# Expert rows in padded groups of 512, one load per choice and group, and a reordered z stage

### What is the reference?

```python
def reference(x, src, dst, ...):
    ...
    x = x + _L0_gnn_ref(_layernorm(x), ...)
    x = x + _L0_ffn_ref(_layernorm(x)[None], ...)[0]   # 4 experts, 2 per node
    x = x + _L1_gnn_ref(_layernorm(x), ...)            # z = layernorm(x) @ W.T, attention over edges
    x = x + _L1_ffn_ref(_layernorm(x)[None], ...)[0]   # 8 experts, 2 per node
    return x
```

```python
# the core of both expert blocks, per node
for e in range(E):
    h = gelu(xn @ W1[e] + b1[e])
    y = y + gate[e] * (h @ W2[e] + b2[e])              # gate is zero but for 2 experts
```

### What does the change do?

The row areas of a group have 512 rows (125 partitions use 500, 12 are padding, which is set to zero at the kernel's start), so that one transfer of 128 partitions loads a choice of a group; each choice has its own semaphore. In the z stage the reciprocal stands ahead of the next group's statistics, ScalarE's steps of a loop turn stand in another order, and there are fewer warming matmuls.

```diff
                 pool.dma_start(c.x_rows[0:1, :], zeros[0:1]).then_inc(table_out, 16)
+                rows = 4 * (128 - P)
+                for i in range(2):
+                    beside = c.y_rows[i * ROWS_I + 1:i * ROWS_I + 1 + groups * 512, :].rearrange("(g r) d -> g r d", r=512)[:, 512 - rows:, :]
+                    pool.dma_start(beside, zeros.unsqueeze(1).broadcast_to([groups, rows, D])).then_inc(beside_out, 16)
...
                 act.wait_ge(table_out, 48)
+                act.wait_ge(beside_out, 32)
                 act.wait_ge(gate_sum, 1)
...
-    link(v.scalar_tensor_tensor(four, four, float(4 * (P - 1)), found[:, 1, :], ALU.mult, ALU.add))
+    link(v.scalar_tensor_tensor(four, four, float(4 * 127), found[:, 1, :], ALU.mult, ALU.add))
...
-    row = i * ROWS_I + 1 + g * 4 * P
-    return c.y_rows[row:row + 4 * P, :].rearrange("(p j) d -> p j d", j=4)[:, 0:j1 - j0, :]
+    row = i * ROWS_I + 1 + g * 4 * 128
+    return c.y_rows[row:row + 4 * 128, :].rearrange("(p j) d -> p j d", j=4)[:, 0:j1 - j0, :]
...
-def add_backs(v, link, c, g, done, backs):
+def add_backs(v, link, c, g, gathered, done, backs):
     for i, back in enumerate(backs):
+        v.wait_ge(gathered[i][g], 16)
         for j in range(j0, j1):
             ins = v.scalar_tensor_tensor(c.x[:, j, :], back(j), c.gate[:, i, j:j + 1], c.x[:, j, :], ALU.mult, ALU.add)
...
 # ToOutput.sync and ToZ.sync
-            for i, to in enumerate((c.xl, self.y_back)):
-                for part in PARTS:
-                    sp.dma_start(to[part, j0:j1, :], back_rows(c, i, g)[part]).then_inc(gathered[g], 16)
+            for i, to in enumerate((c.xl_all, self.y_back)):
+                sp.dma_start(to[:, j0:j1, :], back_rows(c, i, g)).then_inc(gathered[i][g], 16)
...
 # ToZ.tensor
-        pe.wait_ge(gathered[0], 16 * 2 * len(PARTS))
+        pe.wait_ge(gathered[0][0], 16)
         keep_warm(pe, c, self.ps_wa, 32)
         for g in range(groups):
             ...
-            keep_warm(pe, c, self.ps_wa, 4)
+            if g < early:
+                keep_warm(pe, c, self.ps_wa, 2)
             if g:
                 product(g - 1)
...
 # ToZ.scalar
-        for g in range(groups + 3):
+        for g in range(groups + 1):
+            if 1 <= g <= early:
+                norm.apply(act, c.xl, c.x, g - 1)
             if g < groups:
                 norm.root(act, g)
-            if 1 <= g <= early:
-                norm.apply(act, c.xl, c.x, g - 1)
-            if 2 <= g <= groups + 1:
-                turn_back(g - 2)
-            if 3 <= g < early + 3:
+            if 3 <= g:
                 keep(g - 3)
+            if g:
+                turn_back(g - 1)
...
 # ToZ.vector
         for g in range(groups):
-            v.wait_ge(gathered[g], 16 * 2 * len(PARTS))
-            add_backs(v, link, c, g, x_ready, ...)
-            norm.begin(v, link, c.x, g)
+            add_backs(v, link, c, g, gathered, x_ready, ...)
             if 1 <= g <= early:
                 norm.turn_over(v, link, g - 1)
+            norm.begin(v, link, c.x, g)
```

More of the change, by code:

```diff
@@ L286, in _ @@
                 link(v.tensor_scalar(c.trash[:], c.row[:, 0:c.trash.shape[1]], 128.0, c.col[:, 0:1], ALU.mult, ALU.add))
-                link(v.tensor_scalar(c.trash[:], c.trash[:], float(2 * ROWS_I + 4 * (P - 1)), None, ALU.add))
+                link(v.tensor_scalar(c.trash[:], c.trash[:], float(2 * ROWS_I + 4 * 127), None, ALU.add))
                 link(v.memset(c.zeros_b[:], 0.0))
@@ L390, in block_gcn @@
         val, val_rest = tab.edge, per_item
-        zeros = gate1[0:1, :]
+        zeros = gate1[0:len(NODE_GROUPS), :]
         last_i = m.sb("last_i", [1, 2, EP - E1], I32)
@@ L419, in block_gcn @@
         spa_in, spa_ready, xl_ready = m.sem("spa_in"), m.sem("spa_ready"), m.sem("xl_ready")
-        zeroed, table_out = m.sem("zeroed"), m.sem("table_out")
+        zeroed, table_out, beside_out = m.sem("zeroed"), m.sem("table_out"), m.sem("beside_out")
         chain = m.sem("gcn_chain")
@@ L448, in block_gcn @@
             by_fifth = found[0:P, 0:P // J, :]
-        c.xl = Memory(nc, keep).sb("xl_nodes", [P, J, D])
+        c.xl_all = Memory(nc, keep).sb("xl_nodes", [128, J, D])
+        c.xl = c.xl_all[0:P]
         ids = c.ids = EdgeIds(m)
@@ L503, in _ @@
                 pool.dma_start(c.dst_pad[E1:EP].unsqueeze(0), last_i[:, 1, :]).then_inc(table_out, 16)
-                pool.dma_start(c.x_rows[0:1, :], zeros).then_inc(table_out, 16)
+                pool.dma_start(c.x_rows[0:1, :], zeros[0:1]).then_inc(table_out, 16)
+                rows = 4 * (128 - P)
+                for i in range(2):
+                    beside = c.y_rows[i * ROWS_I + 1:i * ROWS_I + 1 + groups * 512, :].rearrange("(g r) d -> g r d", r=512)[:, 512 - rows:, :]
+                    pool.dma_start(beside, zeros.unsqueeze(1).broadcast_to([groups, rows, D])).then_inc(beside_out, 16)
                 pool.wait_ge(table_out, 48)
@@ L1263, in late @@
     def late(self, m):
-        self.y_back = m.sb("y_back", [P, J, D])
+        self.y_back = m.sb("y_back", [128, J, D])
     def begin_tensor(self, pe):
@@ L1298, in vector @@
         for g in range(len(NODE_GROUPS)):
-            v.wait_ge(gathered[g], 16 * 2 * len(PARTS))
-            add_backs(v, link, c, g, x_ready, (lambda j: c.xl[:, j, :], lambda j: self.y_back[:, j, :]))
+            add_backs(v, link, c, g, gathered, x_ready, (lambda j: c.xl[:, j, :], lambda j: self.y_back[0:P, j, :]))
 class ToZ:
@@ L1324, in late @@
     def late(self, m):
-        self.y_back = m.sb("y_back", [P, YS, 4, D])
+        self.y_back = m.sb("y_back", [128, YS, 4, D])
         self.xt = m.sb("z_xt", [128, K, 2, 4 * P])
@@ L1358, in load @@
                 sp.wait_ge(x_ready, g - YS + 1)
-            for i, to in enumerate((c.xl[:, j0:j1, :], self.y_back[:, g % YS, 0:j1 - j0, :])):
-                for part in PARTS:
-                    sp.dma_start(to[part], back_rows(c, i, g)[part]).then_inc(gathered[g], 16)
+            for i, to in enumerate((c.xl_all[:, j0:j1, :], self.y_back[:, g % YS, 0:j1 - j0, :])):
+                sp.dma_start(to, back_rows(c, i, g)).then_inc(gathered[i][g], 16)
         def store(g):
@@ L1473, in vector @@
         for g in range(groups):
-            v.wait_ge(gathered[g], 16 * 2 * len(PARTS))
-            add_backs(v, link, c, g, x_ready, (lambda j: c.xl[:, j, :], lambda j: self.y_back[:, g % YS, j % 4, :]))
-            norm.begin(v, link, c.x, g)
+            add_backs(v, link, c, g, gathered, x_ready, (lambda j: c.xl[:, j, :], lambda j: self.y_back[0:P, g % YS, j % 4, :]))
             if 1 <= g <= early:
                 norm.turn_over(v, link, g - 1)
+            norm.begin(v, link, c.x, g)
             if g > ZS:
@@ L1552, in block_experts @@
         chain, x_ready, known = m.sem("chain"), m.sem("x_ready"), m.sem("known")
-        gathered = [m.sem(f"gathered{i}") for i in range(groups)]
+        gathered = [[m.sem(f"gathered{i}_{g}") for g in range(groups)] for i in range(2)]
         tail = tail_of(nc, c, io, m, (ps_x, ps_h + ps_y, (*ps_y, ps_cnt, ps_h[1], ps_inv)))
@@ L2163, in program @@
         with ExitStack() as of_xl:
-            c.xl = Memory(nc, of_xl).sb("xl_windows", [P, J, D])
+            c.xl_all = Memory(nc, of_xl).sb("xl_windows", [128, J, D])
+            c.xl = c.xl_all[0:P]
             c.wts = ExpertWeights(nc, of_xl, "L1_ffn", NE1, scaled=True)
```

### Where does the old version spend its time?

How to read it: one execution, slowest core, us unless ns; L and a number is a source line. 1 busy time by engine, 2 the same in 40 slices (tenths; PEclk the granted TensorE clock), 3 DMA queues, 4 the chain that set the end, 5 groups by cost and what they waited for, 6 DMA issues and landing times. The chain is left out here.

```text
span 1726.8 us, 29170 instructions
## 1 busy us (share of the span) xinstructions
PE 1231.6 (71%) x8246; PEld 877.4 (51%) x8247; DVE 1245.1 (72%) x2894; ACT 350.8 (20%) x816; POOL 907.1 (53%) x914
## 2 busy tenths in 40 slices
PE   1667669878897499996824767666666645899990
PEld 0456534434443499894613333333434424799990
DVE  5988679889988677776566888866666687454445
ACT  0202400000000144442500111111110112344440
POOL 2000077777773166662077777777777710455540
PEclk9655669989999699998856988887777777899995
DMA  5053021231240144446399434343433326122227
GB/s 124 18 196 108 6 50 35 51 91 32 38 132 9 43 136 135 133 135 182 92 351 309 117 106 108 106 108 106 108 106 107 106 92 227 58 70 70 70 64 232
DMA packets 83434, 188.50 MB, mean 109 GB/s; under 512 B 21146, under 2 KB 39825, under 8 KB 82682
## 3 DMA queue, kind: packets, MB, share of 16 engines
q0 software_dynamic: 38960, 86.81, 19.5%
q1 hardware_dynamic: 44382, 100.68, 18.4%
HBM read 156.44 MB, written 31.39 MB: 109 GB/s over the span
## 5 line engine op out<-in xcount | busy, mean ns | idle before, releaser
L1874 POOL DMA_INDIRECT windows_ring<-z_table,tables_src_i x415 | 398.9, 961 | 190.2 <-issue 122.6
L1898 PE MATMUL windows_part<-windows_ring,windows_prob 128*125 128x257 f32 x830 | 313.0, 508 | 154.9 <-DVE windows_acc L1991 137.9
L1898 PEld LDWEIGHTS windows_part<-windows_ring,windows_prob 128*125 128x125 f32 x830 | 176.1, 242 | 291.5 <-issue 271.8
L952 POOL DMA_INDIRECT gat_edges_ring<-h_table,gcn_ids_src_i x256 | 243.9, 953 | 82.3 <-issue 77.7
L983 PE MATMUL gat_edges_ps_sum<-gat_edges_payload,gat_edges_hi_hot 128*125 128x500 f32 x512 | 240.0, 626 | 49.3 <-DVE gat_edges_payload L1066 49.3
L1639 PEld LDWEIGHTS L_ffn_ps_h<-L_ffn_xs_t,L_ffn_w_now 128*128 128x128 f32 x1728 | 210.3, 194 | 17.4 <-issue 7.4
L1639 PE MATMUL L_ffn_ps_h<-L_ffn_xs_t,L_ffn_w_now 128*128 128x128 f32 x1728 | 215.8, 279 | 4.4 <-DVE L_ffn_xs_t L1716 1.8
L1596 POOL DMA_INDIRECT L_ffn_xs<-x_rows,L_ffn_from_i x108 | 121.8, 1128 | 161.0 <-DVE L_ffn_from_i L1193 128.7
L1649 PE MATMUL L_ffn_ps_y<-L_ffn_w_all,L_ffn_hidden_s 128*128 x864 | 204.1, 380 | 0.0
L1607 POOL DMA_INDIRECT y_rows<-L_ffn_y,L_ffn_to_i x108 | 126.4, 1170 | 146.0 <-DVE L_ffn_y L1725 146.0
L1991 DVE TENSOR_TENSOR windows_acc<-windows_part,windows_acc 125x257 f32 x415 | 176.7, 426 | 24.2 <-issue 8.0
(11 more groups left out here) (410 smaller groups left out, 1453.2 us busy)
## 6 DMA issues: line engine op xcount, KB each, us to landing
windows_dst_line<-dst_line_dram SPq DMA_DIRECT2D x24, 576.0 KB, 6.9
gcn_hi_line<-hi_line_dram SPq DMA_DIRECT2D x26, 512.0 KB, 4.3
L_ffn_attr<-in_edge_attr_dram SPq DMA_DIRECT2D x50, 250.0 KB
L_ffn_w_all<-in_L_ffn_W_dram SPq DMA_DIRECT2D x24, 512.0 KB, 9.8
gat_edges_hi_line<-hi_line_dram SPq DMA_DIRECT2D x32, 250.0 KB
windows_ring<-z_table,tables_src_i POOLq DMA_INDIRECT x415, 2.8
L_ffn_y_back<-y_rows SPq DMA_DIRECT2D x12, 448.0 KB
gat_edges_ring<-h_table,gcn_ids_src_i POOLq DMA_INDIRECT x256, 2.4
```

The costliest lines, as they stand in the source:

```text
L952: pool.indirect_dma_start(ring[:, slot, u, :], None, c.h_table, at).then_inc(gathered[slot], 16)
L1874: pool.indirect_dma_start(ring[:, s, u, :], None, c.z_table, at).then_inc(gathered[s], 16)
L1898: ins = pe.matmul(part[bank][:, 0:D + 1], prob[:, half, u, :], ring[:, s, u, 0:D + 1], start=True, stop=True)
```

### How fast was the old version?

| what | value |
|---|---|
| time, median of 3 | 1730.87 us (1730.19 to 1731.19) |
| the profiled execution | 1728.64 us, span 1726.8 us |
| busy, share of the span | PE 71%, DVE 72%, ACT 20%, POOL 53% |
| first z loads issued to the last z product | 796.1 to 857.0 us |
| output loads issued to the last add | 1690.5 to 1720.5 us |

### Faster or slower?

New time over old: 0.9911, so faster.

The changed kernel takes 1714.63 us (median of four runs, 1713.29 to 1715.68) against 1730.53 us before (median of four, 1729.07 to 1731.19): a ratio of 0.9911, 95% interval 0.9897 to 0.9925.

| stretch | before | after | difference |
|---|---|---|---|
| start to the first z load | 796.13 | 794.79 | -1.3 |
| first z load to VectorE's first add | 7.22 | 3.71 | -3.5 |
| first add to the first gather of the windows stage | 60.52 | 54.69 | -5.8 |
| that gather to the first output load | 826.61 | 828.59 | +2.0 |
| first output load to the end | 36.32 | 29.72 | -6.6 |

What follows compares the result with a forecast made beforehand. VectorE was taken to pace the z stage until 838, then TensorE, and full DMA engines the output. Taking 7 us (z stage) and 0.5 us (output) from 1730.9 gave about 1723.4 us, range 1718.8 to 1728.0.

Steps and rivals of the forecast that it cites:

- the DMA engines are full at the output, the bytes stay, so fewer, larger transfers give perhaps 0.5 us: At the output, with DMA share 1.04 at 299 GB/s and the bytes kept, fewer, larger transfers save perhaps 0.5 us.
- VectorE wait again after its earlier start: At the output, VectorE would start sooner but wait again; no size of its own was given.
- VectorE starts after one choice, for about 2 us: Opening of the z stage: VectorE and the warming start after half the bytes, 512 KB, saving about 2 us.
- the reciprocal ahead of the statistics, earlier copies and less warming give 5 us together: z stage: groups normalized and turned 2 us sooner, about 3.6 us less warming; these overlap, counted as 5 us together.
- The cap: z stage: VectorE's unchanged 5.6 us per group limits the gain from order and less warming, counted as 5 us together.
- the granted clock falls to half with less warming: z stage after 838: TensorE's 19.40 us of work would grow some 15 us, to about 1738 us; slower had 0.05.
- The zero rows at the start: Kernel start: writing the zero rows lies beside idle engines and costs 0.

### Why was the prediction wrong?

The kernel became 15.9 us faster where 7.5 were forecast, and the main cause of the miss is the load rate at the output: by the stretches, the forecast lacked 6.1 us there, 1.5 at the opening of the z stage and 0.8 in the rest of that stage. The main cause of the gain is that a load of one transfer over 128 partitions runs at 409 GB/s where the old form of 112 and 13 ran at 275; with the old form put back alone the kernel took 1722.9 us instead of 1714.6. The direction was right, and so was most of the z stage.

**The step that failed: the DMA engines are full at the output, the bytes stay, so fewer, larger transfers give perhaps 0.5 us.** The stretch from the first output load to the end fell from 36.3 to 29.7 us, 6.6 us. The loads went from 275 to 409 GB/s at a busy share of 1.03 and 1.02. With only the loads put back to 112 and 13 partitions, they ran at 271 GB/s and the stretch was 36.8 us. A full busy share was read as a ceiling on bytes; here the same share went with 275 and with 409 GB/s. An estimate from the packets counted in those stretches (data packets of 4 KB, 16 engines): before 19 us x 16 x 1.03 / 1276 = 245 ns for one, after 12 us x 16 x 1.02 / 1199 = 163 ns. The trace of before held the warning: the stores at the end of the same stage ran at 367 GB/s at a share of 1.06, in smaller packets. The forecast also had VectorE wait again after its earlier start. It waited only ahead of its first add and was then busy for 21.03 of 21.50 us, so at the output its adds set the pace now, and still faster loads would gain little there.

**Why the packets were slow is the partitions of the transfer, for the larger part.** One transfer of 112 partitions without the second ran at 295 GB/s; the same DRAM bytes on 128 partitions at 408; all bytes in two halves of 64 partitions at 236. The second transfer of 13 partitions goes with the smaller rest between 295 and 271 to 275. That transfers are fewer is the smaller part of the rate: two transfers of 128 partitions with half the columns each reached 377 to 398 GB/s. They did so only after six microseconds at some 300, and the stretch from the first output load to the end was 31.8 us, 2.1 longer than with one transfer; what the number of transfers costs at the start is open. What happens inside, between the DMA engines and the memory, no row shows. The Trainium skill, page SBUF — State Buffer, section "Door 1: The DMA port swizzle", states that partitions 0 to 63 reach only 8 of 16 ports, with about 218 GB/s; the 236 measured are near it and somewhat above. Its section "Can I just issue two DMAs to hit both halves?" answers no, and the trace agrees: 236 GB/s in two halves, 409 in one transfer. For 112 partitions the section on the swizzle has no figure: by its table they reach all 16 ports, four of them with half of their partitions. The run has 295 GB/s, so the number of ports reached does not tell the rate here.

**That VectorE starts after one choice, for about 2 us, was right and a little small.** First load to first add went from 7.22 to 3.71 us, 3.5 us. With the wait per choice but the old form of loads it was 4.3 us, so the wait is worth 2.9; the rest fits faster loads, but that stretch scatters (4.4 us in the kernel with the fast loads and the old order of the z stage).

**That the reciprocal ahead of the statistics, earlier copies and less warming give 5 us together was right.** With only these put back, the time from the first add to the windows stage was 59.6 us instead of 54.7, 4.9 us, and the kernel took 1720.3 us. What each of the three gives was not taken apart. The cap was also right: the transposes now come every 5.63 us on average, VectorE's pace. The form of the loads is worth 0.9 us of this stretch (55.6 with the old loads). That goes with the number of transfers and not with their rate: the three kernels with the new order and one transfer per choice take 54.7 to 54.9 us, the one of 112 partitions among them, and the three with two transfers 55.6 to 55.8.

**That the granted clock falls to half with less warming did not come.** Behind VectorE's part it was 1.00, the higher of its two levels (2.4 GHz), from 832.5 to 848.0 us, as long as TensorE had work, and fell to a mean of 0.61 only in the 5.2 us after that, in which it did nothing. The zero rows at the start cost nothing that can be seen: the first z load came at 793.8 to 796.8 us in the kernels that write them, against 796.1.

The sum by stretches: 2.9 for the wait per choice, 4.9 for the order and the warming, and 8.1 for the form of the loads (0.6 at the opening, within its scatter, 0.9 in the z stage, 6.6 at the output) make 15.9 us; the stretches not touched gave 0.7 back (1.3 earlier at the start, 2.0 later between the stages), which leaves 15.2 of the 15.3 us between the two spans. In the six other kernels that were tried the stretch between the stages was 826.5 to 829.9 us. The 826.5 belongs to the one with the old order of the z stage, as do the 826.6 us of the kernel before, so whether the 2.0 us are scatter or a small price of the new order is open.

### What carries over to other kernels?

Read the GB/s beside the DMA busy share: full engines that move 275 GB/s next to a stretch of 367 are slow packets, not a ceiling. Pad a transfer to SBUF so that one covers all 128 partitions, even when three of them hold nothing; splitting in halves by partitions cost far more than by columns (236 against 377 to 398 GB/s). When several transfers feed one chain of adds, give each its own semaphore, so that work starts after the first.

### What was not expected of the hardware?

- At a busy share of 1.02 to 1.04, loads ran at 409 GB/s in one transfer of 128 partitions, 295 in one of 112, 271 to 275 in 112 and 13, and 236 in 64 and 64; all have 4 KB per partition.
- Stores from 112 and 13 partitions, in rows of 1 KB, ran at 363 to 367 GB/s. The form of 112 and 13 partitions doesn't slow stores as it slows loads; why is open.
- Two kernels loaded at only 312 GB/s in the three microseconds from 1687 (2 KB and 3.5 KB per partition) and at 377 to 408 in the four after them, with shares of 0.96 and 0.97 in the slow part. The one with 2 KB had run at 290 before that, the one with 3.5 KB at 384. The kernel with 4 KB per partition shows 409 from 1685 on. What is behind it stays open.
- The 409 GB/s were loads from DRAM over 12 us. The Trainium skill, page DMA: Bandwidth & Descriptors, section "Where 436 GB/s comes from", names some 358 GB/s as the DRAM side's limit per core and says that it binds. The same page says just ahead of it that this is a core's share when both cores of a pair stream. With the one core at work here the loads ran above it, as that remark allows; that the 358 bind does not hold here.
